# Gated delta rule: the scan as two interleaved chains, its operands prepared by head and dimension

## The edit

The operands of the scan are now prepared in a layout of 128 partitions = 16 heads x 8 dimensions, with tokens ordered inside the row by their place in the block (i), batch and block, 2,048 columns. TensorE projects with whole 128 x 128 matrices. Sums over a head's dimensions (the lengths of k and q, the dot products of k with k) are products with a 0/1 matrix, and what is ready is brought to the scan's layout by 33 groups ("picks") of four products with 0/1 matrices, each followed by one ScalarE copy out of the bank, 21 of them ahead of the scan and 12 between its first blocks. The decayed queries are scaled by their length there, and one operation of each chunk's outputs goes. GpSimd makes no products of q and k any more. In the scan, each of the four VectorE instructions of a block is split in two over the value columns (js), and the two chains alternate; ScalarE's instruction is split too. Removed lines are left out below where the kernel above shows them.

```diff
-QK_OPS = 19
-OUT_OPS = 5 + 2 * BL
+OUT_OPS = 4 + 2 * BL
...
+            M = B * NB
+            g_alpha, g_beta = hist_flat[:, 0:BL * M], hist_flat[:, BL * M:2 * BL * M]
+            g_z, g_tmp = terms_flat[:, 0:BL * M], terms_flat[:, BL * M:BL * M + M]
+            g_pk, k_sq = y_flat[:, 0:6 * M], y_flat[:, 6 * M:10 * M]
+            r_k, r_q = q_raw_flat[:, 0:B * T], q_raw_flat[:, B * T:2 * B * T]
+            q_sq, g_to_end = k_end_flat[:, 0:B * T], k_end_flat[:, B * T:2 * B * T]
+            g_w, g_u, g_ke = (reg2[:, a * B * T:(a + 1) * B * T] for a in range(3))
+            g_gamma, g_gq = o_all, dev.rearrange("p b t -> p (b t)")
+            g_pq = (xa_flat, o_all[:, 0:3 * M], hist_flat[:, BL * M:BL * M + 2 * M], o_all[:, 3 * M:4 * M])
...
+            halves = (slice(0, 2), slice(2, 4))
+            scan, state, carry = ([sem(f"b4_{x}{a}") for a in range(2)] for x in ("scan", "state", "carry"))
...
+                def proj(w, bank, b):
+                    e.matmul(ps[:, bank, :], wt[w], x_aux[:, b, :], start=True, stop=True).then_inc(sem("b4_proj"), 1)
+                for b in range(B):
+                    proj("g_wa", b, b)
+                for b in range(B):
+                    proj("g_wb", 4 + b, b)
+                e.wait_ge(sem("b4_act_read"), 1)
+                for b in range(B):
+                    proj("g_wk", b, b)
+                e.wait_ge(sem("b4_act_read"), 2)
+                for b in range(B):
+                    e.wait_ge(sem("b4_square"), b + 1)
+                    e.matmul(ps[:, 4 + b, :], wt["head_one"], k_sq[:, b * T:b * T + T], start=True,
+                             stop=True).then_inc(sem("b4_sum"), 1)
+                for b in range(B):
+                    e.wait_ge(sem("b4_ln"), b + 1)
+                    proj("g_wv", 4 + b, b)
+                for b in range(B):
+                    e.wait_ge(sem("b4_khat"), b + 1)
+                    proj("g_wq", b, b)
+                e.wait_ge(sem("b4_dve_read"), 1)
+                for b in range(B):
+                    e.wait_ge(sem("b4_square"), B + b + 1)
+                    e.matmul(ps[:, 4 + b, :], wt["head_one"], q_sq[:, b * T:b * T + T], start=True,
+                             stop=True).then_inc(sem("b4_sum"), 1)
+                e.wait_ge(sem("b4_dve_read"), 2)
+                e.wait_ge(sem("b4_ln"), 2 * B)
+                for s_ in range(1, BL):
+                    e.wait_ge(sem("b4_prod"), s_)
+                    for x in range(PAIR0[s_], PAIR0[s_] + BL - s_):
+                        e.matmul(ps[:, x, :], wt["head_one"], g_pk[:, x * M:x * M + M], start=True,
+                                 stop=True).then_inc(sem("b4_dot"), 1)
+
+                def pick(g, matrix, source):
+                    if g >= 2:
+                        e.wait_ge(sem("b4_picked"), g - 1)
                     for b in range(B):
+                        rhs = source(b)
+                        cols_ = rhs.shape[1] if len(rhs.shape) == 2 else rhs.shape[1] * rhs.shape[2]
+                        i = e.matmul(ps[32 * b:32 * b + 32, 6 + g % 2, 0:cols_], matrix, rhs, start=True, stop=True)
+                    i.then_inc(sem("b4_pick"), 1)
+
+                def whole(x):
+                    return lambda b: split_i(x)[:, :, b, :]
+                pick_k = [wt["pick_k"][:, d * 32:d * 32 + 32] for d in range(HD)]
+                pick_v = [wt["pick_v"][:, j * 32:j * 32 + 32] for j in range(4)]
+                e.wait_ge(sem("b4_ready"), READY["ke"])
+                pick(GAMMA, pick_k[0], lambda b: split_i(g_gamma)[:, BL - 1, b, :])
+                for d in range(HD):
+                    pick(KE + d, pick_k[d], whole(g_ke))
+                e.wait_ge(sem("b4_ready"), READY["w"])
+                for d in range(HD):
+                    pick(WW + d, pick_k[d], whole(g_w))
+                e.wait_ge(sem("b4_ready"), READY["u"])
+                for j in range(4):
+                    pick(UU + j, pick_v[j], whole(g_u))
+                for s_ in range(BL):
+                    e.wait_ge(sem("b4_ready"), READY[f"q{s_}"])
+                    view = g_pq[s_].rearrange("p (i b n) -> p i b n", i=BL - s_, b=B)
+                    pick(QK + s_, wt["head_pick"], lambda b: view[:, :, b, :])
+                for d in range(HD):
+                    pick(GQ + d, pick_k[d], whole(g_gq))
...
+                for n_, (sq, r, first) in enumerate(((k_sq, r_k, 2 * B), (q_sq, r_q, 4 * B))):
+                    for b in range(B):
+                        e.wait_ge(sem("b4_proj"), first + b + 1)
+                        e.activation(sq[:, b * T:b * T + T], ps[:, b, :], ACT.Square).then_inc(sem("b4_square"), 1)
+                    for b in range(B):
+                        x, done = r[:, b * T:b * T + T], n_ * B + b + 1
+                        e.wait_ge(sem("b4_sum"), done)
+                        e.activation(x, ps[:, 4 + b, :], ACT.Ln, bias=v("eps6")).then_inc(sem("b4_ln"), 1)
+                        e.wait_ge(sem("b4_ln"), done)
+                        e.activation(x, x, ACT.Exp, scale=-0.5).then_inc(sem("b4_rlen"), 1)
+
+                def picked(g):
+                    bank = ps[:, 6 + g % 2, :]
+                    full = bank.rearrange("p (i n) -> p i n", i=BL)
+                    e.wait_ge(sem("b4_pick"), g + 1)
+                    if g == GAMMA:
+                        i = e.copy(gamma, bank[:, 0:NB])
+                    elif g < WW:
+                        i = e.copy(k_end[:, :, g - KE].rearrange("p (n i) -> p i n", i=BL), full)
+                    elif g < QK:
+                        i = e.copy(y[:, :, g - WW].rearrange("p (n i) -> p i n", i=BL), full)
+                    elif g < GQ:
+                        s_ = g - QK
+                        i = e.copy(qk_dot[:, s_, :, s_:].rearrange("p n i -> p i n"), full[:, 0:BL - s_, :])
+                    else:
+                        i = e.copy(q_raw[:, :, g - GQ].rearrange("p (n i) -> p i n", i=BL), full)
+                    i.then_inc(sem("b4_picked"), 1)
+                for g in range(QK):
+                    picked(g)
                 e.wait_ge(sem("b4_solved"), 1)
                 for n_ in range(NB):
+                    for a, js in enumerate(halves):
+                        if n_:
+                            e.wait_ge(state[a], n_)
+                        e.activation(rank1[:, n_ % 2, js, :, BL], hist[:, n_, js, :], ACT.Copy,
+                                     scale=gamma[:, n_:n_ + 1]).then_inc(carry[a], 1)
+                    if n_ < PICKS - QK:
+                        picked(QK + n_)
...
+                a_, b_, g_, e_, z_ = (by_i(x) for x in (g_alpha, g_beta, g_gamma, g_to_end, g_z))
+                e.wait_ge(sem("b4_act_read"), 1)
+                link(e, e.tensor_copy(g_[:, 0, :], a_[:, 0, :]))
+                e.memset(e_[:, 3, :], -1.0)
+                link(e, e.tensor_scalar(e_[:, 2, :], a_[:, 3, :], -1.0, None, ALU.mult))
+                for i in range(1, BL):
+                    o = e.tensor_tensor(g_[:, i, :], g_[:, i - 1, :], a_[:, i, :], ALU.mult)
+                    if i == BL - 1:
+                        o.then_inc(sem("b4_ready"), 1)
+                        break
+                    link(e, o)
+                    link(e, e.tensor_tensor(e_[:, 2 - i, :], e_[:, 3 - i, :], a_[:, 3 - i, :], ALU.mult))
+                for b in range(B):
+                    e.wait_ge(sem("b4_rlen"), b + 1)
+                    e.tensor_tensor(split_i(g_k)[:, :, b, :], tokens_by_i(ps[:, b:b + 1, :])[:, :, 0, :],
+                                    tokens_by_i(r_k[:, b * T:b * T + T].unsqueeze(1))[:, :, 0, :],
+                                    ALU.mult).then_inc(sem("b4_khat"), 1)
                 e.wait_ge(sem("b4_act_read"), 2)
+                e.wait_ge(sem("b4_khat"), B)
+                link(e, e.tensor_tensor(g_z, g_k, g_beta, ALU.mult))
+                e.wait_ge(sem("b4_proj"), 4 * B)
+                e.scalar_tensor_tensor(out=split_i(g_u), in0=tokens_by_i(ps[:, B:2 * B, :]), scalar=-1.0,
+                                       in1=split_i(g_beta), op0=ALU.mult, op1=ALU.mult).then_inc(sem("b4_dve_read"), 1)
+                e.wait_ge(sem("b4_ready"), READY["gamma"])
+                link(e, e.tensor_tensor(g_w, g_z, g_gamma, ALU.mult))
                 for s_ in range(1, BL):
+                    if s_ > 1:
+                        e.wait_ge(sem("b4_prod"), s_ - 1)
+                    link(e, e.tensor_tensor(z_[:, s_:, :], z_[:, s_:, :], a_[:, 1:BL + 1 - s_, :], ALU.mult))
+                    w = (BL - s_) * M
+                    e.tensor_tensor(g_pk[:, PAIR0[s_] * M:PAIR0[s_] * M + w], g_z[:, s_ * M:], g_k[:, 0:w],
+                                    ALU.mult).then_inc(sem("b4_prod"), 1)
+                e.wait_ge(sem("b4_rlen"), 2 * B)
+                e.tensor_tensor(split_i(g_q), tokens_by_i(ps[:, 0:B, :]),
+                                tokens_by_i(r_q.rearrange("p (b t) -> p b t", b=B)), ALU.mult).then_inc(sem("b4_dve_read"), 1)
```

(165 more changed lines are left out.)

83 lines of the change are left out of this document (6 added, 77 removed).

## The program it belongs to

```python
B, T, D = 4, 512, 128; H, HD = 16, 8
xc = silu(causal_depthwise_conv(rmsnorm(x, norm1_w), conv_w) + conv_b)
q = l2norm((xc @ wq).reshape(b, t, H, HD))
k = l2norm((xc @ wk).reshape(b, t, H, HD))
v = (xc @ wv).reshape(b, t, H, HD)
beta = sigmoid(xc @ wb)          # one per head and token
alpha = sigmoid(xc @ wa + 4.0)
def step(S, inp):                # S: b, H, HD, HD, float32
    q_, k_, v_, b_, a_ = inp
    S = a_[..., None, None] * S
    pred = einsum('bhkv,bhk->bhv', S, k_)
    S = S + k_[..., :, None] * (b_[..., None] * (v_ - pred))[..., None, :]
    return S, einsum('bhkv,bhk->bhv', S, q_)
h = x + scan(step, S0, ...) @ wo
```

## The kernel as it stood

| what | value |
|---|---|
| time, median of 3 runs | 2053.94 us (2052.16 to 2056.39) |
| profiled execution, its span | 2057.97 us, 2055.8 us |
| busy: TensorE, VectorE, ScalarE, GpSimd | 1599.0, 1424.8, 891.7, 478.0 us |
| chain that ended last | TensorE 65%, VectorE 25%, ScalarE 4%, issue 4% |
| of it, lines 1435, 1427, 1442 of the scan | 4%, 3%, 2% |
| VectorE in the scan, lines 1435, 1427, 1442, 1432, mean of one (1247 to 1480 us) | 619, 404, 320, 303 ns |
| GpSimd, lines 1463 and 1468, mean of one | 1332, 2349 ns |

### One profiled run, no edit

How to read it: one execution, slowest core, us unless ns; L and a number is a source line. 1 busy time by engine, 2 the same in 40 slices (tenths; PEclk the granted TensorE clock), 3 DMA queues, 4 the chain that set the end, 5 groups by cost and what they waited for, 6 DMA issues and landing times.

```text
span 2055.8 us, 23221 instructions
## 1 busy us (share of the span) xinstructions
PE 1599.0 (78%) x7584; PEld 735.5 (36%) x7584; DVE 1424.8 (69%) x2595; ACT 891.7 (43%) x1856; POOL 478.0 (23%) x599
## 2 busy tenths in 40 slices
PE   6799999999999699997995300222397599988998
PEld 2345544545454222222441000222333245533443
DVE  7477766677676678875547999999757677744343
ACT  2466555565565156664334301122133156654332
POOL 0000000000000212112780475444203123103443
PEclk8899999999999789999997655555599789989999
DMA  4000000000000322300000000000100222200000
GB/s 176 1 1 1 1 1 1 1 1 1 1 1 1 80 59 68 104 2 1 0 0 0 0 0 0 1 0 1 61 0 0 71 69 86 50 1 1 0 0 21
DMA packets 19618, 44.54 MB, mean 22 GB/s; under 512 B 3820, under 2 KB 12844, under 8 KB 18732
## 3 DMA queue, kind: packets, MB, share of 16 engines
q1 hardware_dynamic: 18156, 40.31, 6.6%
q10 hardware_dynamic: 1344, 2.75, 0.6%
HBM read 33.02 MB, written 9.44 MB: 21 GB/s over the span
## 4 chain that ended last, share of the span: by engine, by line
PE 65%; DVE 25%; ACT 4%; issue 4%; DMA 1%; POOL 1%; SPq 0%; ACTq 0%; POOLq 0%; DVEq 0%
PE ps L493 7%; PE ps L459 7%; PE ps L787 5%; PE ps L471 5%; PE ps L807 5%; PE ps L826 5%; DVE arena L1435 4%; PE ps L443 3%; PE ps L1092 3%; PE ps L1207 3%; PE ps L1208 3%; PE ps L1103 3%; DVE arena L1427 3%; PE ps L1215 2%; DVE arena L1442 2%
## 5 line engine op out<-in xcount | busy, mean ns | idle before, releaser
L953 DVE TENSOR_REDUCE stat<-ps 128x1 f32<-128x512 f32 (+3 forms) x512 | 279.5, 582 | 96.4 <-PE ps L811 47.5
L882 ACT ACTIVATE arena<-ps 128x512 f32<-128x512 f32 (+3 forms) x512 | 247.2, 515 | 149.6 <-PE ps L826 76.7
L575 ACT ACTIVATE arena<-ps,stat 128x544 f32<-128x544 f32 x256 | 180.6, 710 | 220.6 <-DVE stat L614 220.6
L1549 PE MATMUL ps<-cent,reg 128*128 128x64 f32 x256 | 56.7, 407 | 279.8 <-POOL cent L1479 265.0
L614 DVE TENSOR_REDUCE stat<-ps 128x1 f32<-128x544 f32 x256 | 173.6, 720 | 145.1 <-PE ps L459 144.2
L807 PE MATMUL ps<-arena 72*128 72x512 bf16 (+3 forms) x512 | 184.0, 367 | 35.6 <-DMA arena<-b_parts 30.8
L826 PE MATMUL ps<-arena 75*128 75x512 bf16 (+3 forms) x512 | 179.3, 354 | 8.1 <-ACT arena L882 5.7
L459 PE MATMUL ps<-arena 64*128 64x272 f32 x1024 | 155.0, 422 | 13.4 <-ACT arena L575 11.7
L493 PE MATMUL ps<-arena 128*64 128x512 f32 (+1 forms) x640 | 158.0, 606 | 6.1 <-DVE arena L634 5.4
L1336 ACT ACTIVATE arena<-arena 128x32 f32<-128x32 f32 x128 | 45.0, 352 | 258.1 <-DVE arena L1442 187.6
L1549 PEld LDWEIGHTS ps<-cent,reg 128*128 128x128 f32 x256 | 55.2, 332 | 282.0 <-issue 138.9
(11 more groups left out here) (290 smaller groups left out, 2950.4 us busy)
## 6 DMA issues: line engine op xcount, KB each, us to landing
arena<-b_parts SPq DMA_DIRECT2D x168, 96.0 KB
b_parts<-arena SPq DMA_DIRECT2D x64, 128.0 KB, 1.8
reg<-wM_dram SPq DMA_DIRECT2D x1, 3072.0 KB, 10.2
arena<-b_parts ACTq DMA_DIRECT2D x24, 96.0 KB
reg<-wB_dram SPq DMA_DIRECT2D x1, 2048.0 KB, 12.2
reg<-wM_dram SPq DMA_DIRECT2D x1, 2048.0 KB, 16.8
reg<-wD_dram SPq DMA_DIRECT2D x1, 1913.0 KB, 11.4
wF_sb<-wF_dram SPq DMA_DIRECT2D x1, 1476.0 KB, 20.6
```

The costliest lines, as they stand in the source:

```text
L575: e.activation(prob_of(P, r).rearrange("p (a k) -> p a k", a=2), score_banks(r), ACT.Exp, bias=x_neg[:, at_:at_ + 1], accum_out=x_sums[:, ...
L882: e.activation(p_t[:, m % 8, q0:T], ps[:, S1 + m % S2, q0:T], ACT.Exp).then_inc(exp_done, 1)
L953: e.tensor_reduce(nm[:, G % 2, u // 4, u % 4:u % 4 + 1], ps[:, step % S1, 0:keys(u)], AX.X, ALU.max, negate=True).then_inc(max_done, 1)
```

## Measured

Change in run time: -3.4%.

The changed kernel takes 1986.3 us (median of 4 runs, 1980.37 to 1991.18) against 2055.16 us before (4 runs): the ratio is 0.966, 95% interval 0.9643 to 0.9677. The profiled execution took 1991.18 us and spans 1989.4 us, 66.4 less than before.

What follows compares the result with a forecast made beforehand. The prediction took the tail of VectorE's work, preparation then scan, to set the stage's end. From 2054 us it subtracted 40 for the preparation and 17 for the scan, giving 1997 us, range 1966 to 2028.

Steps and rivals of the forecast that it cites:

- The preparation: From the first projection to the first scan product: 112.9 us before, forecast at 73 us, 40 less.
- the two solves: In the preparation on VectorE: 24 instructions of 512 columns, forecast at 18 us.
- the products of q and k: In the preparation on VectorE: q with k, forecast at 10 us.
- the stretch ahead of VectorE's first product of k with its length: Start of the preparation until k's length: projections, sigmoids, squares, logarithms on cold engines, forecast at some 20 us.
- VectorE's work from there to the solves: In the preparation: scaled k, q, their decayed forms and the products, forecast at about 22 us.
- The 21 picks ahead of the scan: In the preparation: ScalarE's strided copies at about 1.2 us each, forecast to mostly hide under the solves.
- An undisturbed block of the scan: Eight halves plus line 1435's surplus: 1.2 to 1.3 us instead of 1.43, 154 to 166 us in all.
- The rival, that short instructions issue no faster than about 0.2 us apart: In the scan: a block then takes 1.75 us, part of the way to slower; slower had chance 0.05.
- Twelve copies between the first blocks: In the scan: ScalarE's copies between its first blocks, forecast to cost about 9 us.
- The disturbance by GpSimd: In the scan: 45 us before; 35 at best, about 60 if each of twice as many products waits for GpSimd.
- The scan's sum: Blocks, copies and disturbance of the scan together: about 212 us, 17 less than before.
- The path to a much slower kernel: Blocks of 1.75 us, disturbance doubled to 85, picks not hidden giving back 35: about 2130 us; slower had chance 0.05.

## Review

### Why the prediction was right, and where it missed

The forecast was 1997 us with a range of 1966 to 2028; 1986.3 was measured, 10.7 us below it.

**The preparation, right in its sum and in part by luck.** It was forecast to fall from 113 to 73 us by the sum of its new instructions; it fell to 71.2. Two parts hold: the two solves were put at 18 us and took 17.4 (24 products of 0.69 us and their gaps), the products of q and k at 10 and took 9.9. Two others missed and cancelled: the stretch ahead of VectorE's first product of k with its length was put at 20 us and took 15.2 (1127.54 to 1142.73), and VectorE's work from there to the solves at 22 and took 27.3 (to 1169.99). Of the excess 3.7 us are in two places: the four products of 512 columns that scale k take 4.78 us and the one of 2,048 that scales q takes 3.75, against the forecast's prices of 2.50 and 2.3. What makes them slower, the bank that they read or the order of their columns, was not tried.

The 21 picks ahead of the scan (four products with 0/1 matrices on TensorE and a copy by ScalarE each) were put at 1.2 us each, mostly hidden under the solves. They took 23.7 us (1174.02 to 1197.67) and are hidden only just: the last copy ends 0.3 us behind VectorE's last instruction, so that the path by TensorE and ScalarE ends the preparation, and not the tail of VectorE's work.

The forecast named both causes, half as many columns and no GpSimd beside VectorE, but did not weigh them. **The main cause of the measured gain is the second:** with only GpSimd's products of q and k left out of the old kernel, its preparation fell from 112.9 to 85.8 us and the kernel from 2056.59 to 2028.43. That is 27.1 us of the preparation's 41.7; a product of 2,048 columns fell from 10.78 to 2.29 us in that run. The layout brought 14.6 us, net of the 9.9 us of q and k products that it put on VectorE. The same silence, at the start of the scan, is worth 7.0 us more: with the new preparation and one chain the scan took 221.7 us instead of 228.6, because VectorE's first product behind the preparation no longer takes 7.39 us beside GpSimd's scaling of q by its decay. Together 34 of the 66 us; the two interleaved chains, with 18.0, and the layout follow. This counts the 9.9 us of q and k products against the layout. Counted against the silence, they leave 24 us to the silence and 24.5 to the layout, so the two weigh the same. And the silence needs the layout. In the old one the same products on VectorE would cost about 24 us, an estimate from its own rows: four products and four sums of 4,096, 3,072, 2,048 and 1,024 columns take 4.4, 3.4, 2.3 and 1.2 us each, and three small products 1.4. That would leave some 3 of the 27.1 us, where the new layout pays 9.9 and keeps 17.2. No run moved them so.

**An undisturbed block of the scan, right in its mechanism.** It was forecast at 1.2 to 1.3 us, with a fixed part of 0.07 us for each independent instruction and a surplus of the strided product that makes the new state; it takes 1.18, just below the range (the surplus is about 0.09: two halves of 0.25 us instead of 0.21). The mechanism was right: with the chains one after the other the same instructions take 1.94 us a block and the kernel 2085.0 us. The rival, that short instructions issue no faster than about 0.2 us apart, is out: halves of neighbouring chains start 0.13 to 0.18 us apart. (Its 1.75 us a block was also more than eight starts of 0.2 us, 1.6, with that surplus.)

**Twelve copies between the first blocks, wrong.** They were priced at about 9 us, with no working given; two ScalarE carries of 0.35 us and a copy of 1.18 one after the other in each block would come to nearly that. The pair of carries (ScalarE's column of each half of the state) takes 0.52 and a copy of 512 columns 1.01 to 1.07, and they overlap: the copies start 1.23 us apart (1207.16 and 1208.39). The first twelve blocks take 14.95 us, where twelve of 1.18 are 14.2: the cost is 0.8 us (with GpSimd's outputs left out they take 15.47, a cost of 1.3).

**The disturbance by GpSimd, in between.** It was bounded by 35 and about 60 us; with GpSimd's outputs left out the scan fell by 49.4 us with two chains and by 37.8 with one. The upper bound rested on twice as many products each waiting for an instruction of GpSimd. That is seldom what happens: with two chains 77 of 512 half products were held up by more than 0.1 us, with one chain 61 of 256 whole ones. Mostly one half of a pair waits and the other passes with it (2.09 and 0.21 us); in 8 of the 69 pairs that were held up each half waited for a GpSimd instruction of its own (1.00 and 1.29 us). Nothing is gained either. In 15.5 us from the start of the outputs of the first chunk of 16 blocks VectorE gets through 57 halves, 7.1 blocks, where the old kernel got through 29 instructions, 7.25 blocks. So while GpSimd works a block's pace is GpSimd's, with one chain or two, and the interleaving saves 18.0 us, where it saves 29.6 with the outputs left out.

**The scan's sum, nearer than its terms.** The forecast of 212 us stands for about 160 of undisturbed blocks, 9 of copies and 43 of disturbance; measured are 153.5 (154.3 with the outputs left out, less the copies), 0.8 and 49.4, together 203.7. Two terms were too long by 6.5 and 8.2 us and one too short by 6.4, so that part of the miss was made up for by luck. The path to a much slower kernel (2130 us) did not open: neither the starts 0.2 us apart nor a doubled disturbance nor picks out in the open came.

The Trainium skill, page "SBUF — State Buffer", section "SBUF: two separate sides", says that VectorE and GpSimd share one pair of ports as an exclusive lock, held for a whole instruction, and that a VectorE operation with two SBUF inputs needs it against a GpSimd operation that reads SBUF. The traces agree: products of two SBUF operands take 1 to 2 us beside GpSimd's outputs, and the first reductions of a block, with one input, stay between 302 and 304 ns through the whole scan of the kernel before.

The Trainium skill, page "VectorE: DVE Perf Modes", section "The DRAIN you can't avoid", reports eight copies that took equally long with a semaphore after each as with one after the last. The runs here compare something else, as both orders carry the same semaphores: the eight halves take 1.94 us when six of them wait for the one just before and 1.18 when an independent one always stands between. So what costs time here is a wait for the direct predecessor, and not the semaphore.

### What to carry to other kernels

Before an array is made smaller, look at what stretches its instructions: compare the same shape beside a busy GpSimd and alone (10.78 and 2.29 us here), because what GpSimd's work cost VectorE (27.1 us) can be more than what the smaller arrays bring (14.6 us), and then ask what that work costs in its new place (9.9 us here, an estimated 24 in the old layout). Where helpers are hidden under the longest path, compare where both end: here they ended 0.3 us apart, so shortening one of them alone would gain at most that. A chain of short dependent VectorE instructions gains from being split into two interleaved chains (1.43 to 1.18 us a block), but only if independent halves really alternate, and only in the time in which GpSimd leaves VectorE alone. Price helpers on another engine by what they hold up: most of ScalarE's copies were nearly as long as a block (1.04 of 1.18 us), and they cost 0.07 us each.

### What the runs showed of the hardware that was not expected

Two neighbouring VectorE products of different chains that wait for GpSimd mostly pass in the same gap between two of its instructions: the pair beside a GpSimd product of 2.44 us takes 2.22 us, 2.09 for the first half and 0.21 for the second, where one whole product of the kernel before took 1.98 beside one of 2.37. In 8 of 69 pairs each half waited for an instruction of its own. ScalarE's copy of 512 columns from a bank took 1.01 to 1.07 us when it wrote every 32nd number of a row (128 bytes apart), not more than the 1.18 of the kernel before with every eighth; copies of 512 columns in contiguous runs elsewhere in the kernel take 0.59. TensorE's granted clock in the preparation rose from 0.59 to 0.91 with more matrix products in it. TensorE lies on the path that ends that stage, with its first 16 projections (8.64 us) and with every pick (1.1 us). Projections start 0.85 us apart there at a granted clock of 0.50 (1128 to 1130 us) and 0.43 at 1.00 (1134 to 1137), so the clock bears on the stage's length; how much was not tried.
